# Deformable convolution and mixture of experts: other scratch for the last coordinates, experts' weights in four pieces, a later load of the convolution's weights

**Profile.** One profiled execution on the slowest core, in us unless ns is written; L12 is line 12 of the kernel. 1 busy time (PEld: TensorE's weight loads), 2 busy tenths in 40 slices (PEclk: granted clock), 3 DMA queues, 4 the chain that ended last, 5 costly groups with the idle time before them and its releaser, 6 DMA issues.

```text
span 3112.4 us, 73586 instructions
## 1 busy us (share of the span) xinstructions
PE 3012.7 (97%) x22895; PEld 2802.7 (90%) x22895; DVE 2760.4 (89%) x7815; ACT 2105.2 (68%) x3897; POOL 1549.7 (50%) x1166
## 2 busy tenths in 40 slices
PE   6897899999999999999999999999999999999998
PEld 6896799999999999999999999999999999999997
DVE  5787899999999999999999999999999999999984
ACT  5565666766776766766677676676677676667664
POOL 0003655555555555555555555555555555555540
PEclk9898999999999999999999999999999999999999
DMA  8887777777777777777777777777777777767750
GB/s 242 249 241 236 284 229 223 229 236 233 232 232 231 226 234 229 224 232 238 230 232 231 230 226 235 226 225 234 237 230 230 230 229 232 232 222 228 237 162 14
DMA packets 247929, 702.94 MB, mean 226 GB/s; under 512 B 41387, under 2 KB 74947, under 8 KB 247499
## 3 DMA queue, kind: packets, MB, share of 16 engines
q0 software_dynamic: 165888, 604.05, 60.2%
q1 hardware_dynamic: 81995, 98.33, 10.5%
HBM read 647.41 MB, written 54.87 MB: 226 GB/s over the span
## 4 chain that ended last, share of the span: by engine, by line
PE 77%; DVE 11%; issue 6%; SPq 3%; ACT 2%; DMA 1%; DVEq 0%; POOL 0%; ACTq 0%; POOLq 0%
PE ps L1073 22%; PE ps L1088 20%; PE ps L1104 18%; PE ps L1045 9%; DVE samp L804 5%; DVE moe L833 3%; PE ps L1145 2%; SPq L305 2%; PE ps L1000 1%; DVE h_lo L822 1%; PE ps L1157 1%; DVE sT_lo L810 1%; PE ps L1058 1%; PE ps L1014 1%; ACT moe L498 1%
## 5 line engine op out<-in xcount | busy, mean ns | idle before, releaser
L402 POOL DMA_INDIRECT work<-table,set_a x576 | 737.0, 1280 | 895.1 <-DVE samp L804 527.8
L402 POOL DMA_INDIRECT work<-table,set_b x576 | 810.3, 1407 | 564.2 <-DVE samp L804 436.5
L1073 PE MATMUL ps<-cw,sT_hi 128*128 128x256 f32 x4608 | 873.5, 286 | 14.9 <-ACT sT_lo L503 14.9
L584 ACT ACTIVATE sT_hi<-ps 128x512 fp32r<-128x512 f32 x576 | 343.8, 597 | 737.3 <-PE ps L1045 737.1
L1073 PEld LDWEIGHTS ps<-cw,sT_hi 128*128 128x128 f32 x4608 | 743.6, 190 | 57.2 <-ACT sT_lo L503 18.6
L1088 PE MATMUL ps<-tnT_hi,big 128*128 128x512 f32 x2048 | 767.6, 415 | 1.8 <-ACT moe L545 1.8
L1104 PE MATMUL ps<-big,h_hi 128*128 128x256 f32 x4096 | 746.6, 280 | 6.0 <-DVE moe L833 5.9
L804 DVE SCALAR_TENSOR_TENSOR samp<-work,set_a,samp 128x256 f32<-128x256 f32 x1728 | 720.3, 481 | 12.9 <-ACT samp L484 9.6
L804 DVE SCALAR_TENSOR_TENSOR samp<-work,set_b,samp 128x256 f32<-128x256 f32 x1728 | 718.3, 479 | 10.5 <-ACT samp L484 9.2
L1073 PE MATMUL ps<-cw,sT_lo 128*128 128x256 f32 x2304 | 654.2, 284 | 0.0
L1104 PEld LDWEIGHTS ps<-big,h_hi 128*128 128x128 f32 x4096 | 633.8, 188 | 13.1 <-issue 5.4
(11 more groups left out here) (134 smaller groups left out, 3267.0 us busy)
## 6 DMA issues: line engine op xcount, KB each, us to landing
table<-work SPq DMA_DIRECT2D x128, 256.0 KB, 4.3
work<-in_x SPq DMA_DIRECT2D x32, 512.0 KB, 5.3
xc<-in_x SPq DMA_DIRECT2D x32, 512.0 KB, 4.5
out<-moe SPq DMA_DIRECT2D x64, 256.0 KB, 2.8
work<-table,set_a POOLq DMA_INDIRECT x576, 5.3
work<-table,set_b POOLq DMA_INDIRECT x576, 5.9
moe<-in_w SPq DMA_DIRECT2D x2, 2048.0 KB, 9.7
sets<-small SPq DMA_DIRECT2D x27, 90.0 KB, 4.2
```

The source lines that it names most:

```text
L402: pool.indirect_dma_start(out=work[:, n % SLOTS, :], out_offset=None, in_=table_first if first else table_flat, in_offset=bass.IndirectOff ...
L584: act.activation(sT_hi[:, m % 2, :, :, :].rearrange("p q k n -> p (q k n)"), bank(m % 2), ACT.Copy).then_inc(s_shi, 1)
L1073: ins = pe.matmul(ps[:, 2 + j // 2, (j % 2) * C:(j % 2 + 1) * C], h[:, m % 2, q, k, :], cw[:, t, k, part * C:(part + 1) * C], start=False, ...
```

**Old kernel.**

| what | value |
| --- | --- |
| time, median of 3 runs (lowest, highest) | 3113.14 us (3112.21, 3114.04) |
| the profiled execution: its own time, its span | 3114.25 us, 3112.4 us |
| TensorE matmuls, VectorE, ScalarE, GpSimd busy (share of the span) | 97%, 89%, 68%, 50% |
| window 16 to 24 us: TensorE busy, DMA share | 0.79 of 8 us, 0.85 |
| window 269 to 285 us: TensorE busy, VectorE busy, granted clock | 6.75 and 9.02 of 16 us, 0.66 |
| window 285 to 310 us: the same | 18.61 and 19.71 of 25 us, 0.74 |
| issue to landing, median: load of `xc` (512 KB), of the convolution's weights (2304 KB), of w1 or w2 (2048 KB) | 4.5 us, 9.7 us, 9.7 us |
| ScalarE's conversion of w1 and of w2 (L473), one instruction each | 3.61 us at 272.90, 3.63 us at 306.35 |

**Reference program.**

```python
# x: (4, 256, 64, 64) float32
x = x + deform_conv(ln_c(x))     # 3x3 conv gives 18 offsets per pixel; 9 bilinear
                                 # samples of 256 channels per pixel; 256x2304 weights
t = tokens(x)                    # 16384 tokens of 256 channels
n = ln_t(t)
top-2 of softmax(n @ router_w.T) over 8 experts -> combine
ffn = n + sum_e combine[:, e] * (gelu(n @ w1[e] + b1[e]) @ w2[e] + b2[e])
x = from_tokens(t + ffn)
```

**Modification.** The scratch of the late coordinates moves from the slots 7 and 8 of `work` to `xc`, a part of `moe` and of `small`; the set before them moves from slot 5 to `xc`. The gathers wait for less, the first load of `xc` comes after the late coordinates, and with it the addition of the bias to it. The splits of w1 and w2 are made in four pieces each. The load of the convolution's weights is issued after the fourth load of x instead of the second, and its splits one step later.

```diff
-M_HIGH, M_LOW = (1, 7), (3, 9)
+PIECES = 4
+M_HIGH, M_LOW = (1, 10), (2, 12)
...
-        set_before_late = work[:, 5, 0:2 * WI].rearrange("p (s n) -> p s n", s=2)
+        xcf = xc[:, :, :].rearrange("p k n -> p (k n)")
+        set_before_late = xcf[:, 0:2 * WI].rearrange("p (s n) -> p s n", s=2)
...
-        late = work[:, 7:9, :].rearrange("p s n -> p (s n)")
+        W4, X4 = 72 * N_LATE, 2 * WI
+        late_pos, late_flr = [xcf[:, X4 + W4 * n:X4 + W4 * (n + 1)] for n in range(2)]
+        late_t36 = xcf[:, X4 + 2 * W4:X4 + 2 * W4 + W4 // 2]
+        late_gt = moe[:, 0, 2 * N_LATE * WI:2 * N_LATE * WI + W4]
+        late_clp = sm(48, W4)
+        late_flr_i, late_hi1, late_lo0 = late_clp.bitcast(i32), late_pos, late_gt
...
+        def piece(z):
+            return slice(z * NW // PIECES, (z + 1) * NW // PIECES)
...
             sp.dma_start(obias[2 * OC:3 * OC, :], off_b).then_inc(s_bias, 16)
-            sp.dma_start(stage_w[:, 0:NC_], conv_w).then_inc(s_convw, 16)
...
                     load_set(0, 1)
-                    load_again(0)
                 phase_a(i, i % 2)
+                if i == 1:
+                    sp.dma_start(stage_w[:, 0:NC_], conv_w).then_inc(s_convw, 16)
...
-            sp.wait_ge(s_ehi, 1)
-            sp.wait_ge(s_elo, 1)
+            sp.wait_ge(a_set, G)
+            load_again(0)
+            sp.wait_ge(s_ehi, PIECES)
+            sp.wait_ge(s_elo, PIECES)
             sp.dma_start(stage_e, w2).then_inc(s_stage, 16)
...
                     if first and n == 5:
                         pool.wait_ge(a_xn, G)
-                        pool.wait_ge(s_set, 16 * O_LATE)
                     if first and n == 7:
                         pool.wait_ge(a_t2, G)
-                        pool.wait_ge(a_set, G)
...
-                if 2 <= i < 5:
+                if 3 <= i < 6:
                     act.wait_ge(s_convw, 16)
-                    weights_high(i)
+                    weights_high(i - 1)
...
-            def experts_high(n):
+            def experts_high(n, z):
                 act.wait_ge(s_stage, 16 * (n + 1))
-                act.activation((w1h, w2h)[n].rearrange("p e k n -> p (e k n)"), stage_e, ACT.Copy).then_inc(s_ehi, 1)
+                act.activation((w1h, w2h)[n].rearrange("p e k n -> p (e k n)")[:, piece(z)], stage_e[:, piece(z)],
+                               ACT.Copy).then_inc(s_ehi, 1)
...
-                    if first and m in M_HIGH:
-                        experts_high(M_HIGH.index(m))
+                    if first and m == 1:
+                        x_and_bias(0)
+                    for n, at in enumerate(M_HIGH):
+                        if first and 0 <= m - at < PIECES // 2:
+                            for z in (2 * (m - at), 2 * (m - at) + 1):
+                                experts_high(n, z)
...
             first_corner(0, 1, True)
-            x_and_bias(0)
...
                 dve.wait_ge(a_ot, G)
-                dve.wait_ge(a_t2, G)
-                for q in range(2):
-                    dve.wait_ge(s_tab[q], 16 * 4 * (G // 2))
+                dve.wait_ge(s_set, 16 * O_LATE)
...
-                if 3 <= i < 6:
-                    weights_low(i - 1)
+                if 4 <= i < 7:
+                    weights_low(i - 2)
...
-                    if first and m in M_LOW:
-                        experts_low(M_LOW.index(m))
+                    for n, at in enumerate(M_LOW):
+                        if first and 0 <= m - at < PIECES:
+                            experts_low(n, m - at)
```

More of the change, by code:

```diff
@@ L666, in coords @@
                 if r == 10:
-                    if isinstance(i, int) and i == O_LATE - 1:
-                        dve.wait_ge(a_xn, G)
-                    elif not isinstance(i, int) or i >= 1:
+                    if not isinstance(i, int) or 1 <= i < O_LATE - 1:
                         dve.wait_ge(s_set, 16 * i)
@@ L776, in _, with experts_low @@
                     phase_a(2 * two + q, q)
[L777 to L780, removed]
+            def experts_low(n, z):
+                dve.wait_ge(s_ehi, PIECES * n + z + 1)
+                dve.tensor_tensor((w1l, w2l)[n].rearrange("p e k n -> p (e k n)")[:, piece(z)], stage_e[:, piece(z)],
+                                  (w1h, w2h)[n].rearrange("p e k n -> p (e k n)")[:, piece(z)].bitcast(f32),
                                   ALU.subtract).then_inc(s_elo, 1)
@@ L1181, in _ @@
             phase_b(0, True, False, False, True)
-            pe.wait_ge(s_elo, 2)
+            pe.wait_ge(s_elo, 2 * PIECES)
             pe.wait_ge(s_b2, 1)
```

**Forecast.** The prediction took the kernel as bound by TensorE, 97% of the span. It summed 2 us at the start and 7 us by the end of group 0 to 9 us, and forecast 3104 us, range 3096 to 3112.

**After the run.** Change in run time: +0.19%.

| | before | after |
| --- | --- | --- |
| time, median of 20 runs each (lowest, highest) | 3113.68 us (3110.99, 3117.12) | 3119.04 us (3117.59, 3123.22) |
| the profiled execution's span | 3112.4 us | 3121.4 us |
| window 269 to 290 us: TensorE, VectorE busy (of 21 us), granted clock | 10.62, 13.39, 0.62 | 6.89, 10.52, 0.50 |
| window 400 to 3000 us: TensorE busy (of 2600 us) | 2580.85 | 2580.94 |

The kernel became slower: ratio 1.0019, 95% interval 1.0012 to 1.0025, or 5 to 6 us. The loop is what it was; the time was lost at the joint.

The account below looks back on a forecast made before the run.

Parts of the forecast that it names:

- That the late coordinates cannot start earlier and that the eighth gather goes much sooner: Joint: late coordinates stay released by TensorE at 269.49; the eighth gather, at 277.35 before, goes some 18 us sooner.
- That ScalarE waits for xc: Joint: ScalarE waits in order for xc's load, then converts two pieces; pair 3 starts near 287 instead of 285.6.
- The sum: Joint, load of xc behind the stores of sets: 276.62 + 1.93 + 4.5 to landing + 1.32 for bias, about 284.4.
- That this would be caught up and 7 us won by the end of group 0: Group 0: without long blocks VectorE is about 3 us earlier per old block from pair 9, some 7 us by the end.
- That freed gathers are worth the 6.67 us wait that they remove: Joint: with the eighth gather sooner, the 6.67 us that VectorE waited for its samples need not be spent.
- That the start wins 2 us by the later load of the convolution's weights: First steps of phase A: third load of x lands some 5 us sooner, of which 2 us are gained.
- The way to the other side that was named: Joint: late xc holds ScalarE and first convolution until 285 or later, TensorE at half clock; costs 4 us, 3117; slower: 0.06.

**Why the prediction was wrong: the late load of xc cost what was expected to be caught up.**

The main cause of the measured outcome is the load of xc for group 0. Its place became scratch of the late coordinates, so the load comes after them, and ScalarE meets it in its program ahead of the scalings of pair 3 and waited 11.31 us for it. With this part alone put into the kernel before, the kernel took 3118.61 us against 3112.15 us (ratio 1.0020, 1.0011 to 1.0029); with this part alone taken out of the change, 3112.92 us (1.0000, 0.9991 to 1.0009). The whole change has 1.0019.

- **That the late coordinates cannot start earlier and that the eighth gather goes much sooner: right.** VectorE was released by TensorE at 270.84 (269.49 before), the gather was issued at 262.27 instead of 277.35, 15.1 us sooner where 18 were forecast.
- **That ScalarE waits for xc: right, mis-sized.** The sum had the load ending with its bias at 284.4 us and pair 3 near 287. The load was issued at 279.91 and ended ScalarE's wait at 286.13, 6.2 us after its issue, where the sum took 4.5; the late coordinates had also begun 1.4 us later in this profile. With its bias (1.33 us) the load was done at 287.46, 3.1 us after the sum. Behind it stood two pieces of w1 (1.99 us), which the sum counted, and the bias of the experts (0.40 us), which it left out. Pair 3 began at 290.50, 4.9 us later than before. In the kernel before, ScalarE did such work (3.61 us for w1 from 272.90) while it waited for a gather; now it stood after the wait. The delay was put at 1.4 us, to be caught up; the late load alone, in the kernel before, cost 6.5 us of the time.
- **That this would be caught up and 7 us won by the end of group 0, since the pieces leave no long block and gathers run ahead: this step failed.** From the late coordinates to the last statistics of group 0 the change took 88.19 us where the kernel before took 80.94. Smaller pieces did not keep the gathers from being held. Some came free 0.8 us after a piece ended, but not those that met a long run of samples. In the change VectorE sampled three pairs without a gap from 302.77 for 7.21 us, the two gathers issued around it took 3.21 and 6.82 us instead of 0.94, and pair 9 began at 314.54 where it began at 310.80 before. At the end of the group the next gathers took 3.29 and 4.44 us beside VectorE's pieces of w2 and samples, and group 1's first pair began at 350.71 after a wait of 4.79 us (343.44 before).
- **That freed gathers are worth the 6.67 us wait that they remove, and that the loop passes on what VectorE wins: not borne out even without the late load.** With xc loaded early pair 3 began at 279.71 instead of 285.63, but one gather stood on GpSimd for 11.08 us while VectorE ran without a gap, and VectorE waited 6.90 us four pairs later. The forecast 7 us did appear on VectorE: counted from the start of the late coordinates, it began group 1 7.6 us sooner than before. But two gathers there had stood 2.42 and 4.44 us, VectorE waited 4.42 us ahead of group 1's second pair, and 1.7 us of the lead were left at the last statistics of group 0. The kernel was as fast as before. When VectorE was made to pause, the same gather took 1.68 us, so it was VectorE that held it; another gather was then held for 6.82 us, and the time was 3115.38 us. With the freed gathers and the weights converted whole, and xc early, the way from the late coordinates to the last statistics of group 0 was 3.4 us shorter than before in the one profile, and the time, 3111.45 us, can't be told from before (0.9994, 0.9985 to 1.0003). The pieces alone, in the kernel before, gave 3114.16 us (1.0007, 0.9998 to 1.0016): no gain.
- **That the start wins 2 us by the later load of the convolution's weights: wrong in these profiles.** The third load of x came 4 us sooner, but one step later ScalarE stood 5.67 us for the convolution's weights, and TensorE's third turn of the normed pixels began at 37.11 against 36.92 us. With the late load of these weights in place and xc loaded early the kernel took as long as before, so no loss of this part shows either. It was not tried alone; the late coordinates started at 267.87 to 269.49 us in the three profiles with the early load of these weights, and at 268.30 to 271.72 in the five with the late one, so no gain is to be seen there.
- **The way to the other side that was named, a late xc that holds ScalarE and the first convolution, is what happened**, with a wait of 13.43 us on TensorE and a granted clock of 0.50 (0.62 before) from 269 to 290 us, which is the level of 1.2 GHz throughout. What of the loss is the clock's was not separated. The forecast put this way at 4 us; it cost 5.4 us in the medians. Slower by over 0.2% was given a chance of 6%, and within 0.2% 32%; the measured ratio, 1.0019, lies just inside the second, and its interval (1.0012 to 1.0025) reaches into the first. The forecast set the loss, which could be read off in order, against a gain by overlap that no row showed.

**What to carry to other kernels.**

When a buffer is borrowed as scratch, ask first which load the borrowing holds back and which engine meets that load in order: the work queued behind the wait, and what the engine did in that time before, belong to the price. A wait that is removed ahead of an engine with little slack is worth its length only if nothing else feeds on the pauses; here gathers that met VectorE's longer runs were held, and the lead went back into waits for them. Do not count on pieces of a long instruction to open a gap for another engine: here some gathers came free at the end of a piece, one stood over three of them, and the pieces alone changed the time by less than the runs can tell (1.0007, 0.9998 to 1.0016).

**What the runs showed of the hardware that was not expected.**

With xc loaded early, a gather that GpSimd issues in 0.94 us elsewhere took 11.08 us while VectorE ran instructions with two operands in SBUF one behind the other, and ended 293.52 - 292.71 = 0.8 us after VectorE's last one. It needs no long instruction: the longest in that stretch was a piece of 1.21 us. The plain subtraction of two tiles does it too. In the kernel before, a gather issued at 288.37, within the 4.42 us subtraction of w1 that ended at 292.43, stood until 293.25:

```profile
286.35 0.97 POOL L402 DMA_INDIRECT work<-table,set_a  x1 [0.31 <-DVE samp L804]
288.37 4.88 POOL L402 DMA_INDIRECT work<-table,set_a  x1 [1.05 <-DVE samp L804]
293.55 0.94 POOL L402 DMA_INDIRECT work<-table,set_a  x1 [0.30 <-issue]
```

The 0.8 us is the same everywhere: of the gathers between 255 and 362 us in the eight profiles, all 60 that took over 1.3 us ended 0.80 to 0.83 us after the end of a subtraction of VectorE or of a run of its samples.

The Trainium skill, "SBUF — State Buffer", section "Who interferes with whom", says that a VectorE instruction with two inputs in SBUF contends with a GpSimd instruction that reads SBUF, that the contention is an exclusive lock, and that the order of issue decides who blocks. The trace agrees for these gathers, whose addresses lie in SBUF (`set_a`): the one of 288.37 was issued after the subtraction had begun at 288.01. The same section of the Trainium skill infers that `tensor_tensor` with two inputs in SBUF does not hold up the issue of DMAs; here the gather of 4.88 us beside a plain subtraction says that it does.

A gather is not held each time: in the kernel before three gathers from 303.09 on took 0.94 to 1.22 us each beside twelve sampling instructions of VectorE, which took 5.00 us instead of 4.83. And the gather of 11.08 us did not come free at the three pieces that ended within its time, while one of the whole change, issued at 298.48, came free at a piece that ended at 299.35 (1.68 us), though VectorE sampled on at once. What decides this was not tried.
